# Expert tiles of 128 rows in place of 256 in a routed feed-forward after attention

## The chip, the cores and the metric

The kernel runs on one core of one Trainium2 chip. The metric is device time in microseconds (us). The profile gives one profiled execution of the kernel, whose span is counted from its first to its last recorded instruction. The engines are PE (matrix), PEld (PE's weight loads), DVE (vector), ACT (scalar), POOL (GpSimd) and SP (the sync engine, which here only issues transfers).

## The reference

Input are 32 sequences of 100 rows with 128 columns, 3200 rows ("tokens") in all.

```
x = x + attention(layernorm(x), ctx)         # 16 heads, causal, 100 keys in reach
z = layernorm(layernorm(x)) * g + b
probs = softmax(z @ rW + rb)                 # 8 experts
two best experts of each row, weights normalised to sum 1
y_e = gelu(z @ W1[e] + b1[e]) @ W2[e] + b2[e]     # 128 -> 256 -> 128
out = x + sum over the two experts of weight * y_e
```

So 6400 pairs of a row and an expert go through the second part, all in float32.

## The kernel before

The first part runs the attention in 8 groups of 4 sequences and routes each group when it is done: every row is written twice, once for each of its experts, into a list in device memory (`z_list`, 3200 places for each expert, 132 numbers a place: the 128 columns, the row's number and its weight). POOL writes these lists with indirect transfers (line 1222).

When all lists are complete, DVE makes a table of tiles (lines 1003 to 1038): for each tile its expert and its first row in the list. The number of tiles is fixed for the worst split over the experts: `TILES = (2 * TOK + NE * (TILE - 1)) // TILE`, which is 32 for `TILE` = 256. A tile is held with 128 rows on the partitions and `HALVES` = 2 halves.

Then the tiles run through the engines. Each engine has its own program, in order, written out for all tiles:

- SP: for tile i from 5 on, waits until tile i-5 has been weighed (`y_weighed`) and transposed, reads the tile's first row into a register (line 425), and issues the load of `z_in[i % 5]` from the list (line 426). There are 5 such buffers (`ZBUF`).
- PE: at step i transposes tile i+2 (line 595, waits for its load), computes the hidden layer of tile i+1 (line 603, 2 products), reads the expert's number of tile i into a register (line 610) and computes the second layer of tile i (line 615, 2 products for each half). In float32 each product is two instructions.
- ACT: copies tile i+2's transpose to `z_cols` with the layer norm's scale (line 757), and applies gelu to tile i+1 (line 765, twice).
- DVE: at step i makes the scatter addresses of tile i+2 (`y_at`, line 1047, waits for its load), reads its expert into a register and copies that expert's first-layer weights to `w_now` (line 1054, 258 columns); then adds the bias to tile i's result (`y_sum`, line 1062) and multiplies by the row weights (`y_out`, line 1067, which signals `y_weighed`).
- POOL: for each tile and half one indirect transfer of 128 rows from `y_out` to `y_list` (line 1266). There are 8 buffers of `y_out` and `y_at` (`YBUF`).

After the last of these scatters has landed, `y_list` is loaded back in row order (line 303), added to x (lines 1082, 1085) and stored (line 309).

The order on PE that the prediction speaks of:

```python
for i in range(-2, TILES):
    if i + 2 < TILES:
        turn_rows(i + 2)
    if 0 <= i + 1 < TILES:
        hidden(i + 1)
    if i >= 0:
        back(i)
```

Of the kernel before, what the change touches and what calls it, by code (L numbers as in the profile page):

```python
# [24 lines left out]
def xattn_moe_kernel(nc, x, ctx_1024, wq_t, bq, wk_t, bk, wv_t, bv, wo_t, bo,  # L25
                     ln_g, ln_b, r_w, r_b, w1, b1, w2, b2, out):
    B, T, C = x.shape
# [93 lines left out]


    TOK = B * T
    TILE, HALVES = 2 * C, 2
    PER_EXPERT = (TOK + TILE - 1) // TILE
    TILES = (2 * TOK + NE * (TILE - 1)) // TILE
    ROW, ROW_ID, ROW_W = C + 4, C, C + 1
# [1179 lines left out]
```

## Time and profile before

| | us |
|---|---|
| median of 3 runs | 426.39 (423.31 to 427.9) |
| profiled execution | 423.42 |
| its span | 421.8 |

The profiled execution is 1.6 us longer than its span and 3.0 us below the median of the runs. A chain in the profile is followed back from the last instruction to whatever released each step. Square brackets in a timeline hold how long the engine stood still ahead of an instruction, and what ended that; "issue" there means that nothing the profile shows ended it. "SPq" and "PEldq" are the queues of SP and PE, which read registers and issue.

### The profile page before, as it was taken

To read this page: it belongs to the slowest core of one execution; us is meant where nothing else is said; L and a number is where in the kernel's file an instruction comes from. 1 tells how busy PE (TensorE), PEld (TensorE's weight loads), DVE (VectorE), ACT (ScalarE), POOL (GpSimd) and SP (SyncE) were. 2 spreads that over 40 slices of the span, in tenths; PEclk is the share of its full clock that TensorE was granted. 3 is DMA by queue.
4 is the path that set the end of the run, shared out by engine and by line. 5 is a ranking of instruction groups with operands and counts; after the bars stand their busy time and mean duration, and the time that the engine had idled before them with its cause. 6 is when DMAs were issued, how large, how long until landed. Compare 5 with 4: busy or idle time off the path is not lost.

```text
span 421.8 us, 10022 instructions
## 1 busy us (share of the span) xinstructions
PE 305.2 (72%) x3288; PEld 215.4 (51%) x3288; DVE 249.1 (59%) x758; ACT 227.0 (54%) x531; POOL 220.1 (52%) x332
## 2 busy tenths in 40 slices
PE   2749889999998999999999994221099899882000
PEld 1325566666665666665565553211088788662000
DVE  1414547768796795887879865637236556442072
ACT  3336688887986877868867624020066566550000
POOL 6883101233318637358266485876317777777400
PEclk9999999999999998999999895555579999998555
DMA  3499989997976959857855010101124444331166
GB/s 103 139 240 235 257 195 280 245 327 179 258 220 162 287 152 231 232 133 214 214 163 155 2 43 10 30 25 33 42 66 106 100 113 105 100 94 33 26 245 195
DMA packets 61667, 63.16 MB, mean 150 GB/s; under 512 B 9793, under 2 KB 58437, under 8 KB 61617
## 3 DMA queue, kind: packets, MB, share of 16 engines
q1 hardware_dynamic: 52844, 52.98, 47.5%
q0 software_dynamic: 5120, 6.69, 5.3%
q10 hardware_dynamic: 3652, 2.86, 2.1%
q8 instruction: 27, 0.44, 0.5%
q14 instruction: 24, 0.19, 0.2%
HBM read 40.00 MB, written 23.40 MB: 150 GB/s over the span
## 4 chain that ended last, share of the span: by engine, by line
PE 29%; POOL 27%; issue 22%; DMA 11%; DVE 4%; ACT 2%; SPq 2%; ACTq 1%; POOLq 0%; DVEq 0%
POOL z_list L1222 15%; PE ps L603 5%; PE ps L615 5%; PE ps L508 4%; PE ps L448 4%; DMA z_in<-z_list 3%; DMA k_blk<-y_list 3%; PE ps L489 2%; POOL ln L1189 2%; POOL y_list L1266 2%; PE ps L595 2%; POOL ln L1197 2%; PE ps L492 2%; POOL x_all L1229 1%; DMA z_list<-rows_out,row_at 1%
## 5 line engine op out<-in xcount | busy, mean ns | idle before, releaser
L823 DVE TENSOR_REDUCE maxima<-ps 100x4 fp32r<-100x400 f32 x128 | 72.7, 568 | 62.2 <-PE ps L448 60.8
L678 ACT ACTIVATE probs<-ps 100x400 f32<-100x400 f32 x128 | 64.6, 504 | 42.6 <-PE ps L492 41.2
L1222 POOL DMA_INDIRECT z_list<-rows_out,row_at x64 | 64.9, 1013 | 21.1 <-issue 17.6
L448 PE MATMUL ps<-k_blk,q_rows 128*100 128x400 f32 x128 | 57.7, 451 | 11.5 <-DMA q_rows<-q_split 6.6
L672 ACT COPY ps<-causal 100x400 f32<-100x400 f32 x126 | 63.5, 504 | 4.2 <-DVE maxima L823 4.1
L1241 POOL TENSOR_TENSOR attn_t<-nd,r_den 128x200 f32<-128x200 f32 x16 | 9.8, 610 | 76.7 <-DVE r_den L841 76.7
L508 PE MATMUL ps<-probs,v_all 100*32 100x100 f32 x1024 | 49.6, 266 | 0.0
L489 PE MATMUL ps<-shifts,picks 116*100 116x400 f32 x128 | 48.6, 379 | 1.0 <-issue 1.0
L508 PE MATMUL ps<-probs,den_mask 100*32 100x100 f32 x1024 | 46.7, 255 | 0.0
L492 PE MATMUL ps<-q_blk,k_rows 128*100 128x400 f32 x128 | 45.4, 355 | 0.0
L757 ACT ACTIVATE z_cols<-ps,cols 128x256 f32<-128x256 f32 x32 | 18.0, 564 | 47.7 <-PE ps L595 47.7
L1266 POOL DMA_INDIRECT y_list<-cs_or_y,y_at x32 | 31.6, 987 | 23.3 <-DVE y_at L1047 15.4
L508 PEld LDWEIGHTS ps<-probs,v_all 100*32 100x32 f32 x1024 | 20.6, 109 | 35.9 <-issue 27.6
L448 PEld LDWEIGHTS ps<-k_blk,q_rows 128*100 128x100 f32 x128 | 22.0, 172 | 33.2 <-issue 14.9
L603 PE MATMUL ps<-z_cols,w_now 128*128 128x256 f32 x128 | 35.3, 400 | 3.2 <-issue 1.7
L1266 POOL DMA_INDIRECT y_list<-y_out,y_at x32 | 31.4, 980 | 9.8 <-issue 7.9
L615 PE MATMUL ps<-experts_w,hid 128*128 x256 | 35.1, 281 | 0.0
L615 PEld LDWEIGHTS ps<-experts_w,hid 128*128 128x128 f32 x256 | 32.5, 194 | 4.8 <-issue 3.3
L765 ACT ACTIVATE hid<-ps,w_now 128x256 f32<-128x256 f32 x64 | 26.9, 470 | 5.8 <-PE ps L603 5.6
L508 PEld LDWEIGHTS ps<-probs,den_mask 100*32 100x32 f32 x1024 | 28.5, 113 | 0.0
L595 PE MATMUL ps<-ident,z_in 128*128 128x128 f32 x64 | 13.8, 299 | 19.8 <-DMA z_in<-z_list 19.4
L603 PEld LDWEIGHTS ps<-z_cols,w_now 128*128 128x128 f32 x128 | 22.9, 199 | 6.6 <-issue 2.8
(181 smaller groups left out, 551.0 us busy)
## 6 DMA issues: line engine op xcount, KB each, us to landing
k_split<-k_part SPq DMA_DIRECT2D x32, 200.0 KB, 3.9
q_split<-q_part SPq DMA_DIRECT2D x32, 200.0 KB, 3.2
k_blk<-k_split SPq DMA_DIRECT2D x64, 100.0 KB, 3.4
q_rows<-q_split SPq DMA_DIRECT2D x16, 400.0 KB, 4.5
k_rows<-k_split SPq DMA_DIRECT2D x16, 400.0 KB, 4.1
q_blk<-q_split SPq DMA_DIRECT2D x64, 100.0 KB, 3.9
z_in<-z_list SPq DMA_DIRECT2D x32, 132.0 KB
x_all<-in_x SPq DMA_DIRECT2D x8, 200.0 KB
```

The source lines that it names most:

```text
L448: nc.tensor.matmul(bank, q_rows[:, n, b * T:(b + 1) * T], k_blk[:, n, :, b * T:(b + 1) * T], start=False, stop=True, skip_group_check=True ...
L489: nc.tensor.matmul(bank, picks[0:ST_ROWS, b], shifts[0:ST_ROWS, (s // BG) % 2].rearrange("p j t -> p (j t)"), start=True, stop=False)
L492: nc.tensor.matmul(bank, k_rows[:, n, b * T:(b + 1) * T], q_blk[:, n, :, b * T:(b + 1) * T], start=False, stop=True).then_inc(st_ready, 1)
L508: last = nc.tensor.matmul(ps[32 * j:32 * j + 32, BANK_ND + b // 2, at:at + T], lhs, probs[:, s % 4, j], start=(n == 0 and b % 2 == 0 and p ...
L603: nc.tensor.matmul(ps[:, BANK_HID + i % 2 * FC + f, 0:TILE], w_now[i % 3][:, f * C:(f + 1) * C], z_cols[i % 2][:], start=True, stop=True). ...
L615: last = nc.tensor.matmul(ps[:, BANK_Y + i % 2, h * C:(h + 1) * C], hid[i % 2][:, f, h * C:(h + 1) * C], experts_w[:, bass.ds(e, 1), W1_CO ...
L672: nc.scalar.copy(ps[0:T, BANK_S + s % 2, 0:NT], causal[:].bitcast(F32).rearrange("p j t -> p (j t)")).then_inc(bank_masked, 1)
L678: nc.scalar.activation(probs[:, s % 4].rearrange("p j t -> p (j t)"), ps[0:T, BANK_ST + s % 2, 0:NT], ACT.Exp).then_inc(exped, 1)
L765: nc.scalar.activation(hid[i % 2][:, f], ps[:, BANK_HID + i % 2 * FC + f, 0:TILE], ACT.Gelu, bias=w_now[i % 3][:, HF + f:HF + f + 1]).then ...
L823: nc.vector.tensor_reduce(maxima[:, N % 2, at:at + HS], ps[0:T, BANK_S + s % 2, 0:NT].rearrange("p (j t) -> p j t", j=HS), AX_X, ALU.max). ...
L1222: pool.indirect_dma_start(z_list, bass.IndirectOffsetOnAxis(row_at[:, BG * k + b:BG * k + b + 1], 0), rows_out[:, g % 2, k, b], None).then ...
L1266: pool.indirect_dma_start(y_list, bass.IndirectOffsetOnAxis(y_at[i % YBUF][:, h:h + 1], 0), y_out[i % YBUF][:, h], None, bounds_check=2 * ...
```

## The change

```diff
-    TILE, HALVES = 2 * C, 2
+    TILE, HALVES = C, 1
```

`C` is 128. All else follows from these two constants. `TILES` becomes 57 and `PER_EXPERT`, the most tiles that one expert can have, 25 in place of 13. A tile's load carries 66 KB in place of 132 KB, its transpose is one in place of two, its hidden layer has 128 columns in place of 256, its second layer 2 products in place of 4, the operations of ACT and DVE on its data have 128 columns in place of 256. What is done once a tile (the register reads on SP, PE and DVE, the copy of the expert's first-layer weights, the waits) is done 57 times in place of 32. There are 57 scatters of 128 rows in place of 64. The numbers of buffers and the order of the programs stay.

## Rows read from the trace of the kernel before

**Rows 1.** Busy time by stretch: stretch, length, PE, PEld, DVE, ACT, POOL, PE's clock, DMA share, GB/s

```profile
302.00:384.00 82.00, 71.79 (x448) 60.98 (x448) 40.91 (x128) 45.09 (x97) 53.16 (x54) 0.94 0.34 92
384.00:398.00 14.00, 0.00 (x0) 0.00 (x0) 0.00 (x0) 0.00 (x0) 9.78 (x10) 0.61 0.06 15
398.00:421.80 23.80, 0.00 (x0) 0.00 (x0) 11.07 (x16) 0.00 (x0) 0.00 (x0) 0.50 0.61 207
```

**Rows 2.** The chain that ended last, from the first load on: start, us, what

```profile
304.38 2.30 DMA z_in<-z_list
...
322.84 0.44 PE ps L595 x2
...
326.80 2.97 DMA z_in<-z_list
...
329.82 0.44 PE ps L595 x2
...
333.88 2.53 DMA z_in<-z_list
...
336.45 0.44 PE ps L595 x2
...
340.58 2.32 DMA z_in<-z_list
...
394.38 0.98 POOL y_list L1266
...
395.67 2.10 DMA y_list<-y_out,y_at
```

**Rows 3.** Timeline of one tile's round from its transpose: start, us, engine, operation

```profile
342.94 0.44 PE L595 MATMUL ps<-ident,z_in 128*128 128x128 f32 x2
342.99 0.42 DVE L1062 TENSOR_TENSOR y_sum<-ps,b_sb 128x256 f32<-128x256 f32 x1 [0.19 <-PE ps L615]
...
343.45 0.42 DVE L1067 TENSOR_TENSOR y_out<-y_sum,z_in 128x256 f32<-128x256 f32 x1
343.79 0.15 DVE L1047 TENSOR_TENSOR y_at<-z_in,invalid 128x2 uint32<-128x2 f32 x1
...
344.06 0.97 PEld L615 LDWEIGHTS ps<-experts_w,hid 128*128 128x128 f32 x8 [0.22 <-issue]
...
344.29 0.30 DVE L1054 COPY w_now<-experts_w 128x258 f32 x1 [0.35 <-issue]
```

**Rows 4.** PE's register reads, line 610: ns min/median/max, first and last start

```profile
L610 PEldq TENSOR_LOAD <-tile_expert x32: 295/307/507, 308.2 to 380.2; - x32
```

**Rows 5.** Timeline of another round, transpose and second layer

```profile
355.56 0.44 PE L595 MATMUL ps<-ident,z_in 128*128 128x128 f32 x2
...
356.83 0.97 PEld L615 LDWEIGHTS ps<-experts_w,hid 128*128 128x128 f32 x8 [0.33 <-issue]
```

**Rows 6.** Busy time by stretch, the first load of a tile: columns as above

```profile
304.20:305.00 0.80, 0.00 (x0) 0.00 (x0) 0.00 (x0) 0.00 (x0) 0.00 (x0) 0.50 0.69 168
```

**Rows 7.** Groups on DVE by shape: busy us, mean ns, idle us before them

```profile
L1062 DVE TENSOR_TENSOR y_sum<-ps,b_sb 128x256 f32<-128x256 f32 x32 | 13.5, 422 | 16.1 <-PE ps L615 15.6 <-issue 0.3
...
L1085 DVE TENSOR_TENSOR x_all<-x_all,k_blk 100x512 f32<-100x512 f32 x4 | 2.8, 693 | 0.4
```

**Rows 8.** Timeline, the start of the tiles

```profile
305.46 0.16 DVE L1047 TENSOR_TENSOR y_at<-z_in,invalid 128x2 uint32<-128x2 f32 x1 [7.35 <-DMA z_in<-z_list]
...
308.34 1.28 ACT L765 ACT_TABLE_LOAD   x1 [0.33 <-PE ps L603]
...
313.17 0.42 DVE L1067 TENSOR_TENSOR cs_or_y<-y_sum,z_in 128x256 f32<-128x256 f32 x1
```

**Rows 9.** Busy time by stretch, PE's clock around a fall: columns as above

```profile
236.00:240.00 4.00, 3.19 (x47) 1.99 (x45) 3.90 (x9) 2.90 (x6) 1.60 (x2) 1.00 0.00 0
240.00:244.00 4.00, 4.00 (x33) 3.15 (x32) 1.61 (x7) 1.02 (x3) 3.18 (x5) 0.57 0.07 17
360.00:364.00 4.00, 2.77 (x18) 1.95 (x17) 1.79 (x7) 1.90 (x4) 3.08 (x4) 1.00 0.28 81
```

## The prediction

> **What bounds the kernel now.** I read the busy time by stretch first, to see which part the change touches. The lists are done at about 302 us and nothing before that changes except the clearing of smaller stretches of the lists, which waits for nobody. From 302 to 384 us the 32 tiles run through PE, from 384 to 398 only POOL works, and the last 23.8 us load back, add and store [rows 1]. Only the middle 96 us can move. In them PE is busy 71.8 of 82 us and POOL 53.2, so PE seems to be the bound of the tiles and POOL of the end: at 384 us it is ten scatters behind, and a scatter starts every 1.29 us (394.38 to 395.67) [rows 1, 2]. A first look would therefore say: 57 scatters in place of 64, and 57 x 128 = 7296 rows in place of 8192, must gain.
>
> The chain of waits is read second, for what the tiles really wait on, and it shows a round. A load of a tile is issued (326.80), lands 2.97 us later, PE transposes that tile (329.82), and the next load on the chain goes out at 333.88, followed by a transpose at 336.45 and a load at 340.58 [rows 2]. There are five buffers, and the load of tile j goes out when tile j-5 has been weighed. On PE the transpose of tile j stands ahead of the second layer of tile j-2, so a late load holds up the result of j-2, and with it the load of j+3. One round is three tiles. The two whole rounds between the transposes at 322.84, 329.82 and 336.45 took 6.98 and 6.63 us, 2.2 to 2.3 us a tile. PE's own work for three tiles is nearly as long (71.8 us / 32 x 3 = 6.7), which is why the round is not seen in a table of busy times. It is seen on the chain, because the waiting transposes are every third one.
>
> The timeline is read third, for what a round consists of and which pieces go by the tile and not by its rows.
>
> **The round after the change.** From a transpose to the next load's issue it takes 3.96, 4.06 and 4.13 us (322.84 to 326.80, 329.82 to 333.88, 336.45 to 340.58) [rows 2], mean 4.05. Its pieces:
> - Transpose to second layer: 1.12 us in one round, with PE idle 0.22 us for nothing but its own queue, and 1.27 us in another, idle 0.33 [rows 3, 5]. So this piece is already set by the queue and not by the products: after it has issued the hidden layer, PE's queue must read the expert's number (307 ns, up to 507) and work it into an address [rows 4]. That read stays. Halving the hidden layer shortens work that runs beside it. I take 1.1 us after the change, a gain of 0.05 (0 to 0.25).
> - Second layer: four of eight pairs of weight load and product go. The eight weight loads took 0.97 us [rows 3], so 0.48 goes.
> - `y_sum` and `y_out`: 422 ns at 256 columns, 693 at 512, or 1.06 ns a column [rows 7]. 128 columns less are 0.135 us each, 0.27 for both.
> - SP's wake-up, its register read and the issue stay.
>
> That leaves 4.05 - 0.05 - 0.48 - 0.27 = 3.25 us.
>
> The load: four on the chain took 2.30, 2.97, 2.53 and 2.32 us, mean 2.53 [rows 2]. Of the first load the bytes moved from 304.20 to 305.00 at 168 GB/s, that is 0.80 us [rows 6]; the other 1.5 us of a load of 2.30 are there for any size. Half the bytes save 0.4, so 2.1 us. Bounds: nothing saved with 2.53, and the shortest, 2.30 - 0.4 = 1.9. With 0.04 us from landing to transpose the round is 5.4 us, or 1.80 us a tile. A tile of 128 rows at 1.80 us stands against 2.2 for 256.
>
> The row shows a load of which most does not depend on size. The Trainium skill, DMA: Bandwidth & Descriptors, "Anatomy of one DMA — SWDGE (gpsimd) path", puts a transfer at a fixed 2.0 us or so plus its bytes at 436 GB/s, for transfers issued by GpSimd, where this one is SP's. The trace agrees about the fixed part; by the page's rate 67 KB less would save 0.15 us and not 0.4, an estimate that would make the round 5.65 us and the time 4.5 us longer.
>
> **What lies beside it.** DVE's pass over one tile now is 0.46 + 0.34 + 0.50 + 0.30 = 1.60 us (`y_sum` 342.99, `y_out` 343.45, `y_at` 343.79, `w_now` 344.29 and its 0.30) [rows 3]; 0.27 less is 1.33. The copy of the weights and the register read ahead of it are not halved, but 1.33 is under 1.80: hidden, and at 57 x 1.33 = 76 us the next bound if the round were shorter. POOL at 1.29 us a scatter, one a tile, is hidden too. ACT's 45.1 us over 32 tiles are 1.41 a tile [rows 1] and get shorter. All 57 scatters now end with the tiles and not 14 us after them. The longer table (six passes over 456 numbers in place of 256, at 1.06 ns each 1.3 us, and smaller ones, under 2 us in all) is made while DVE would wait 7.35 us for the first load [rows 8, 7]; without that cover it would cost 2 us.
>
> **The sum.** The first tile's result ends at 313.6 us now (313.17 + 0.42). Its hidden and second layer run at half the columns, but gelu's table load of 1.28 us stays on that path [rows 8]; I take 2.4 us less (0 to 3.5), so 311.2. Tiles 0 to 54 are 18 rounds: 18 x 5.4 = 97.2, so 408.4. The last two wait for no load; I take 2.3 us for both (PE's 1.1 us and a little more), 410.7. Then about 0.25 us (my estimate, a wake-up) to POOL's start and 2.10 us from its start to landing, which is 395.67 to 397.77 now [rows 2]: 413.1. Against 397.8 that is 15.3 us more. The span becomes 437.1, the profiled execution 423.4 + 15.3 = 438.7, and the median, 3.0 us above that execution, 441.7. I say 441.
>
> **Rivals.**
> - No load is ever waited for, and DVE's pass is the bound: 311.2 + 56 x 1.36 + 2.35 = 389.7, 8 us earlier than now, 418 us, faster. For it speaks that POOL's 14 us tail does go. It decides in favour once a round is under 3 x 1.36 = 4.1 us; against it, the load and SP, DVE and PE's register read alone make 5.4, and the same round is seen at work before. Chance 0.08.
> - A load of 66 KB takes as long as one of 132 KB (2.53): 5.8 us a round, 18 x 0.4 = 7 us more, 449. Chance 0.17.
> - PE's clock falls to its lower level, 1.2 GHz. PE would stream about 1.0 us of 1.8. It held 2.4 GHz with PE busy 2.77 of 4 us at 360, but fell (0.57) behind a stretch with 3.19 of 4 busy at 236 [rows 9]. The halved work then costs double: 0.48 more for the second layer and 0.15 for transpose to second layer, 6.0 us a round, 452. TensorE: Matmul & The Clock Gate of the Trainium skill, "HAM oscillation — how this bites in real kernels", tells of short bursts of products between waits for transfers that are throttled again each time. Of the two rows above only the one at 236 goes that way. Chance 0.12.
> - Everything at its short end, 5.0 us a round: 432 to 436. Chance 0.15.
> - A round of 4.2 to 4.9 us, for instance if loads profit more from their size than the bytes show: 421 to 431, about as now. Chance 0.07.
>
> **How the numbers follow.** The forecast (436 to 446) has 0.41. The range, 430 to 452, adds the long load, the short end and half of the low clock, and leaves 0.2 out. About 1% (4.3 us) is what a measurement of this kernel tells from no change. Over 1% slower, above 430.7: 0.81. Within 1%: 0.09. Faster by over 1%: 0.10.
>
> **What would show it.** In the profile after, every transpose should be preceded by a wait for a load, 2.1 us from issue to arrival, with loads issued 1.80 us apart. PE should be idle for its queue some 0.5 us ahead of each second layer, since 0.6 us of products stand against 1.1. The last scatter should follow the last tile at once, POOL idle about 0.5 us between scatters. The first result should come at about 311 us, and the last 24 us should be as now. I am wrong if transposes don't wait for loads (then DVE or POOL sets the pace, near 1.3 us a tile), or if the second layer starts within 0.7 us of its transpose (then PE's queue reads ahead, and a round is 4.9).

## The result and the profile after

The median went from 424.85 us (4 runs, one more than the 426.39 above) to 439.73: 14.9 us slower, ratio 1.0336, 95% interval 1.0242 to 1.043. (One of the four runs after, 447.3 us, was disturbed and is left out of the ratio.) 441 had been predicted, within 430 to 452.

The profiled execution after has a span of 438.1 us, 16.3 more. In the busy time by stretch, with columns as in [rows 1]:

```profile
302.00:318.00 16.00, 11.77 (x60) 10.05 (x60) 5.77 (x26) 8.85 (x23) 3.95 (x4) 0.67 0.19 51
318.00:364.00 46.00, 35.91 (x227) 27.84 (x226) 23.95 (x102) 25.06 (x75) 24.44 (x26) 1.00 0.26 73
364.00:410.00 46.00, 36.81 (x228) 28.51 (x228) 23.82 (x101) 24.61 (x74) 25.50 (x26) 1.00 0.24 67
410.00:414.00 4.00, 0.00 (x0) 0.00 (x0) 0.56 (x2) 0.00 (x0) 2.05 (x2) 0.68 0.02 3
414.00:438.10 24.10, 0.00 (x0) 0.00 (x0) 10.99 (x16) 0.00 (x0) 0.00 (x0) 0.50 0.61 204
```

The 14 us in which POOL worked alone [rows 1] have shrunk to two scatters (410 to 414). But the tiles before that end 27 us later (the last `y_out` ends at 410.59 in place of 383.51), with no engine busy for more than about 80% and PE at 2.4 GHz (1.00) from 318 to 410 us. A time lost with every engine idle part of the time is a time of waits. The chain that ended last shows them:

```profile
298.68 2.42 DMA z_list<-rows_out,row_at
...
313.20 1.76 DMA z_in<-z_list
...
315.01 0.33 PE ps L595
...
318.22 1.82 DMA z_in<-z_list
...
320.08 0.33 PE ps L595
...
321.92 0.30 DVE y_sum L1062
...
323.28 3.26 DMA z_in<-z_list
...
326.59 0.34 PE ps L595
```

Against [rows 2] a round (transpose to the transpose three tiles on) is 5.07 us where it was 6.5 to 7.0 (315.01 to 320.08), and 6.51 with a slow load. Halving the rows took a quarter off the round, not half, and there are 57 tiles in place of 32. From the first scatter's start (311.4) to the last (411.7) it is 100.3 us for 56 steps, 1.79 us a tile. The lists had landed 1.0 us earlier than in the execution before (298.68 + 2.42), which is not the change's.

Where a single tile spends its time shows in the timeline of one round and the next; bracketed is the wait ahead:

```profile
349.86 0.29 DVE L1062 TENSOR_TENSOR y_sum<-ps,b_sb 128x128 f32<-128x128 f32 x1 [0.27 <-issue]
350.18 0.29 DVE L1067 TENSOR_TENSOR y_out<-y_sum,z_in 128x128 f32<-128x128 f32 x1
350.39 0.15 DVE L1047 TENSOR_TENSOR y_at<-z_in,invalid 128x1 uint32<-128x1 f32 x1
...
351.03 0.30 DVE L1054 COPY w_now<-experts_w 128x258 f32 x1 [0.48 <-issue]
...
351.43 0.29 DVE L1062 TENSOR_TENSOR y_sum<-ps,b_sb 128x128 f32<-128x128 f32 x1
...
351.94 0.33 PE L595 MATMUL ps<-ident,z_in 128*128 128x128 f32 x1 [0.65 <-DMA z_in<-z_list]
...
352.93 0.52 PEld L615 LDWEIGHTS ps<-experts_w,hid 128*128 128x128 f32 x4 [0.40 <-issue]
```

From the transpose (351.94) to the second layer's weight load (352.93) 0.99 us pass, where [rows 3] have 1.12 with twice the products between. And the sums of waits over the whole stage (waiting instruction, what it waited for, total us, times, longest):

```profile
PEld ps L595 <- DMA z_in<-z_list: 30.0, 28, 17.4
DVE w_now L1054 <- issue: 28.7, 57, 0.9
PEld ps L615 <- issue: 22.3, 55, 0.9
```

55 of 57 second layers wait on PE's own queue, 0.4 us each, and every copy of the weights waits on DVE's, for 0.5 us: both are behind a register read. But only 28 of 57 transposes wait for their load, where the forecast had every one. That raises the question whether the load is really what sets the pace.

### The profile page after: what moved, and what is told of

Same layout as the page of the kernel before. It is cut to its first block, busy times and chain, and to the rows that moved or that the text cites. A ratio compares the mean times of both kernels' runs of the same rounds, so it can differ in the third digit from the quotient of the medians.

```text
span 438.1 us, 10938 instructions
## 1 busy us (share of the span) xinstructions
PE 316.1 (72%) x3353; PEld 219.8 (50%) x3353; DVE 263.5 (60%) x858; ACT 240.3 (55%) x606; POOL 213.1 (49%) x325
## 4 chain that ended last, share of the span: by engine, by line
POOL 31%; issue 23%; PE 16%; DMA 15%; SPq 7%; DVE 4%; ACT 1%; POOLq 0%; DVEq 0%; ACTq 0%
POOL z_list L1222 14%; DMA z_in<-z_list 7%; PE ps L615 5%; PE ps L603 3%; DMA v_all<-y_list 3%; DMA q_rows<-q_split 2%; SPq L329 2%; PE ps L508 2%; SPq L350 2%; POOL ln L1189 2%; PE ps L595 2%; POOL ln L1197 2%; PE ps L448 2%; SPq L425 2%; POOL x_all L1229 1%
## 5 line engine op out<-in xcount | busy, mean ns | idle before, releaser
L757 ACT ACTIVATE z_cols<-ps,cols 128x128 f32<-128x128 f32 x57 | 26.1, 457 | 64.8 <-PE ps L595 63.5
L615 PE MATMUL ps<-experts_w,hid 128*128 x228 | 41.0, 304 | 12.0 <-issue 9.5
L1266 POOL DMA_INDIRECT y_list<-cs_or_y,y_at x29 | 28.4, 979 | 37.2 <-DVE y_at L1047 30.1
L615 PEld LDWEIGHTS ps<-experts_w,hid 128*128 128x128 f32 x228 | 30.6, 195 | 22.3 <-issue 22.3
L603 PE MATMUL ps<-z_cols,w_now 128*128 128x128 f32 x228 | 38.1, 292 | 1.9 <-issue 1.8
L765 ACT ACTIVATE hid<-ps,w_now 128x128 f32<-128x128 f32 x114 | 35.4, 363 | 3.6 <-PE ps L603 3.3
L1266 POOL DMA_INDIRECT y_list<-y_out,y_at x28 | 27.5, 984 | 19.9 <-DVE y_at L1047 13.7
L595 PE MATMUL ps<-ident,z_in 128*128 128x128 f32 x57 | 18.2, 320 | 24.7 <-DMA z_in<-z_list 23.8
L1054 DVE COPY w_now<-experts_w 128x258 f32 x57 | 16.9, 297 | 28.7 <-issue 28.7
L603 PEld LDWEIGHTS ps<-z_cols,w_now 128*128 128x128 f32 x228 | 31.5, 200 | 3.9 <-issue 3.4
```

The source lines that it names most:

```text
L603: nc.tensor.matmul(ps[:, BANK_HID + i % 2 * FC + f, 0:TILE], w_now[i % 3][:, f * C:(f + 1) * C], z_cols[i % 2][:], start=True, stop=True). ...
L615: last = nc.tensor.matmul(ps[:, BANK_Y + i % 2, h * C:(h + 1) * C], hid[i % 2][:, f, h * C:(h + 1) * C], experts_w[:, bass.ds(e, 1), W1_CO ...
L765: nc.scalar.activation(hid[i % 2][:, f], ps[:, BANK_HID + i % 2 * FC + f, 0:TILE], ACT.Gelu, bias=w_now[i % 3][:, HF + f:HF + f + 1]).then ...
L1266: pool.indirect_dma_start(y_list, bass.IndirectOffsetOnAxis(y_at[i % YBUF][:, h:h + 1], 0), y_out[i % YBUF][:, h], None, bounds_check=2 * ...
```

## The experiments

"Stage" is the time from the landing of the last list row to the landing of the last result row, both from the chain of the profiled execution (95.7 us before, 112.7 after). "A tile" is last minus first scatter start over the number of steps. Each ratio is to runs of the kernel before taken beside that kernel; their medians lay between 423.1 and 424.9 us, so a difference of 2 us between two rows of the table says little by itself.

| kernel | median us | ratio to before, 95% interval | stage us | a tile us |
|---|---|---|---|---|
| 128 rows, as changed | 439.73 | 1.0336, 1.0242 to 1.043 | 112.7 | 1.79 |
| + eight load buffers | 433.21 | 1.0172, 1.0127 to 1.0217 | 106.0 | 1.67 |
| + PE reads ahead | 433.18 | 1.0198, 1.0144 to 1.0251 | 103.6 | 1.63 |
| + both | 420.95 | 0.9932, 0.9887 to 0.9976 | 93.5 | 1.45 |
| + both and DVE's read moved | 419.12 | 0.9813, 0.9743 to 0.9884 | 89.6 | 1.38 |
| DVE's read moved, alone | 444.99 | 1.0478, 1.0385 to 1.0572 | 119.3 | 1.91 |
| loads of double size | 447.05 | 1.0545, 1.0438 to 1.0651 | 120.9 | 1.93 |
| 256 rows, eight load buffers | 425.3 | 1.001, 0.9973 to 1.0047 | 95.0 | |
| 256 rows, all three edits | 425.83 | 1.0026, 0.9993 to 1.0059 | 96.9 | |
| 256 rows, half of the scatters | 406.38 | 0.9609, 0.9516 to 0.9701 | 79.7 | |

**Take the load off the path: eight buffers.**

```diff
-    ZBUF, YBUF = 5, 8
+    ZBUF, YBUF = 8, 8
```

> 128-row tiles with eight load buffers in place of five; nothing else. Theory (the round through the load sets the pace, 1.75 us a tile): the load of tile j waits for tile j-8, six tiles of slack in place of three, so no transpose waits for a load any more. Then DVE's pass is next: in the changed kernel, from one y_sum to the next without a wait, 349.86 to 351.43, it takes 1.57 us. 56 x (1.75 - 1.57) = 10 us less than 439.7: about 429. Rival (the register reads in PE's and DVE's queues set the pace and the waits for loads are only what is left over): no change, 438 to 441.

6.5 us under the changed kernel. The load was on the path: behind the first two tiles no transpose waits for one any more. But the gain is smaller than the theory's 10, and the bound that took over is not DVE's pass alone. Its waits, and one loop in its timeline:

```profile
PEld ps L595 <- DMA z_in<-z_list: 18.1, 2, 17.2
```

```profile
355.61 0.30 DVE L1054 COPY w_now<-experts_w 128x258 f32 x1 [0.48 <-issue]
...
355.98 0.52 PEld L603 LDWEIGHTS ps<-z_cols,w_now 128*128 128x128 f32 x4 [0.21 <-issue]
...
356.92 0.52 PEld L615 LDWEIGHTS ps<-experts_w,hid 128*128 128x128 f32 x4 [0.41 <-issue]
...
357.77 0.29 DVE L1062 TENSOR_TENSOR y_sum<-ps,b_sb 128x128 f32<-128x128 f32 x1 [0.25 <-PE ps L615]
...
358.10 0.29 DVE L1067 TENSOR_TENSOR cs_or_y<-y_sum,z_in 128x128 f32<-128x128 f32 x1
...
358.31 0.15 DVE L1047 TENSOR_TENSOR y_at<-z_in,invalid 128x1 uint32<-128x1 f32 x1
...
358.94 0.30 DVE L1054 COPY w_now<-experts_w 128x258 f32 x1 [0.48 <-issue]
```

The hidden layer of a tile starts 0.07 us after the copy of its weights ends. PE's read and the second layer of the tile before follow, then DVE's result of that one, and only then, behind DVE's read, the copy for the tile two further on. From copy to copy (355.61 to 358.94) it is 3.33 us for two tiles, 1.67 a tile, which is what was measured. Both register reads lie on this loop. PE's own order of work is nearly as long, though. On the chain its second layers start at 353.59, 355.20, 356.92, 358.51 and 360.23 us: steps of 1.60 us, and of 1.72 where the hidden layer waits for the copy (the 0.21 above). So PE's queue with its read would take about 1.60 us a tile by itself, and the loop with DVE adds 0.06.

**Take PE's read off the path.** It moves ahead of the wait for the load:

```diff
             for i in range(-2, TILES):
+                e = expert_of(i) if i >= 0 else None
                 if i + 2 < TILES:
                     turn_rows(i + 2)
...
-                    back(i)
+                    back(i, e)
```

> 128-row tiles, five load buffers; PE reads the expert's number of tile i ahead of the transpose of tile i+2 in place of behind the hidden layer of tile i+1. Theory (the read lies on the round between the load's arrival and the second layer): transpose to second layer falls from 1.0 us to about 0.65, 18 rounds x 0.35 = 6.3 us less: about 433, with DVE's pass (1.57 x 3 = 4.7 us) just under the round that is left. Rival (PE's queue is busy all the time and its sum of work counts, not its place): no change, 438 to 441.

433.2 us, as the theory had it. (The interval of this ratio just overlaps that of the changed kernel; the stage is 9.1 us shorter.) The chain of this kernel shows the second layer directly behind the hidden layer:

```profile
353.49 0.33 PE ps L595
353.82 0.46 PE ps L603 x4
354.28 0.46 PE ps L617 x4
...
354.87 0.30 DVE y_sum L1065
```

From the transpose's start it is 0.79 us to the second layer (353.49 to 354.28), in place of 0.99, and 1.38 to `y_sum`, in place of 1.84 (320.08 to 321.92 in the changed kernel's chain): 0.46 us less a round, where 0.35 was expected, because the second layer itself is shorter too (0.46 in place of 0.71). Transposes wait for loads again, 44 of 57. The read is just as long here (302 ns median in both kernels): where PE waits for a load anyway it no longer shows on the chain.

**Both, as a test of the loop of two tiles.**

> 128-row tiles, eight load buffers, PE's read ahead of the transpose; DVE's read where it was. With eight buffers alone a tile took 1.67 us though no load was waited for. New theory: what was left is a loop of two tiles through the copy of the weights: w_now ends, hidden layer 0.07 later, second layer 0.94 later (PE's read between them), y_sum 0.85, y_out 0.33, y_at 0.21, w_now of two tiles on 0.63, its copy 0.30: 3.33 us, 1.67 a tile. With PE's read moved 0.45 goes: 1.45 a tile, 56 x (1.75 - 1.45) = 17 us under 439.7: about 423. Rival (DVE's own pass of 1.57 us was the bound): 429, as with the buffers alone or a little better, and the gain of all three lay in DVE's read.

1.45 us a tile was worked out, and 1.45 was measured (312.1 to 393.3 over 56). The rival's 1.57 us falls. But that the loop is the bound is not shown by it, as DVE's rows in this kernel tell:

```profile
350.03 0.29 DVE L1065 TENSOR_TENSOR y_sum<-ps,b_sb 128x128 f32<-128x128 f32 x1
...
351.20 0.30 DVE L1057 COPY w_now<-experts_w 128x258 f32 x1 [0.48 <-issue]
...
351.48 0.29 DVE L1065 TENSOR_TENSOR y_sum<-ps,b_sb 128x128 f32<-128x128 f32 x1
```

DVE waits here for nothing but its read, and its own pass takes 1.45 us. (The 1.57 held 0.12 us more between `w_now` and `y_sum`: 0.40, here 0.28.) PE is no less full: busy 9.4 to 9.8 of every 10 us from 330 to 380, its transposes 1.42 us apart on the chain (345.68 to 357.02, 8 steps). The loop, worked out at 1.45, DVE's pass and PE's own order of work now lie so close together that this run can't tell which of them sets the pace. What it shows is that the wait for the load and PE's read together held the changed kernel at 1.79.

**DVE's read moved, alone.** Between `y_sum` and `y_out` its queue waits anyway, but `y_out` starts later and with it the next load:

```diff
                                         ).then_inc(y_summed, 1)
+                if i + 3 < TILES:
+                    experts_at[i + 3] = expert_of(i + 3)
                 dve.wait_ge(y_summed, i + 1)
```

> 128-row tiles, five load buffers; only DVE's read of the expert is moved to between y_sum and y_out. It makes DVE's pass shorter but y_out later (with all three edits y_out started 0.66 to 0.72 us after y_sum in place of 0.33). Theory (the round through the load and y_out sets the pace): 0.35 us more in each of 18 rounds, 6 us slower than 439.7: about 446. Rival (DVE's pass or its loop with PE sets the pace): the same or faster, 434 to 440.

5.3 us slower than the changed kernel. The two rows give the delay, 0.66 us from one start to the other where the rows of the changed kernel above have 0.32 (349.86 to 350.18):

```profile
336.25 0.29 DVE L1063 TENSOR_TENSOR y_sum<-ps,b_sb 128x128 f32<-128x128 f32 x1 [1.10 <-PE ps L615]
...
336.91 0.29 DVE L1070 TENSOR_TENSOR y_out<-y_sum,z_in 128x128 f32<-128x128 f32 x1 [0.37 <-DVE y_sum L1063]
```

0.12 us more a tile is 0.36 a round, the delay. PE's clock was below 1.00 in some of this stage (0.89 from 350 to 380), but the delay is there at full clock too: on the chain, one clean round takes 5.42 us from landing to landing (316.16 to 321.58, clock 1.00), 0.35 more than the 5.07 of the changed kernel. (The intervals of the two ratios overlap, so the clean round is the firmer evidence.) An edit that shortens an engine's pass makes the kernel slower: the round through the load explains that, the rivals don't.

**All three.**

> 128-row tiles with eight load buffers, PE's read ahead of the transpose, and DVE's read of the expert moved to between y_sum and y_out, where DVE's queue waits for y_sum anyway. Theory: no load is waited for, DVE's pass falls from 1.57 to about 1.38 us, PE's queue needs about 1.3, POOL's scatters 1.29: 56 x (1.75 - 1.38) = 21 us less, about 419, 1 to 2% faster than the kernel with 256 rows (424.9). Floor by the scatters: 414. Rival (PE's queue sets the pace whatever the order of its work): 429 or more.

With the load off the path the same edit of DVE helps: 419.1 us, and the fastest complete kernel here, 1.9% under the kernel with 256 rows (1.2 to 2.6%). 1.38 us a tile stands against 1.29 for a scatter. PE is busy 9.4 to 9.6 of every 10 us from 330 to 380 and DVE waits for its results again, so PE's own order of work is the likely bound now; no run takes it away.

**The price of a load's bytes.**

```diff
-                sp.dma_start(z_in[i % ZBUF][:], z_list[bass.ds(row, TILE)].rearrange("(h p) c -> p h c", p=C)
+                sp.dma_start(z_in[i % ZBUF][:], z_list[bass.ds(row, TILE)].rearrange("(h p) c -> p h c", p=C).to_broadcast([C, 2, ROW])
```

> 128-row tiles, five load buffers; each load reads its 128 rows twice, 132 KB in place of 66, into a buffer of double size of which the second half is never used. It prices the bytes of a load by themselves. Theory (the bytes moved for 0.8 us at 132 KB, so 66 KB are 0.4 us, and the load lies on the round of three tiles): up to 18 x 0.4 = 7 us more than 439.7, 444 to 447. Rival 1 (0.15 us for 66 KB): 442. Rival 2 (loads are not on the path any more): no change.

7.3 us more, 0.14 a tile. That is what 0.4 us a load would cost, but the loads' own time moved less. First this kernel, then the changed one (last number: median us from issue to landing):

```profile
z_in<-z_list SPq DMA_DIRECT2D x57, 132.0 KB, 2.2
```

```profile
z_in<-z_list SPq DMA_DIRECT2D x57, 66.0 KB, 2.0
```

The median load is 0.2 us longer, which over 18 rounds is 3.6 us. The loads on the chain, 16 here and 14 in the changed kernel, took 2.52 and 2.22 us in the mean: 0.3 longer, 5.4 us. This execution also had PE's clock below 1.00 in part of the stage (0.83 from 350 to 370, 0.91 from 380 to 416), so the rest can't be put down to bytes. At 1.00, from 318 to 350, two clean rounds on its chain took 5.37 and 5.34 us (transposes at 329.43, 334.80 and 340.14) beside 5.07 and 5.17 in the changed kernel (315.01 to 320.08, 370.99 to 376.16). So 66 KB more cost 0.2 to 0.3 us a round, some 4 to 5 of the 7.3 us; where the rest comes from is open. By the fit in the Trainium skill, DMA: Bandwidth & Descriptors, "Anatomy of one DMA — SWDGE (gpsimd) path", which is for transfers issued by GpSimd, 66 KB would cost 0.15 us, an estimate. The loads here, which SP issues, show 0.2 to 0.3, and the measurement decides. The prediction also said that the trace agrees with the Trainium skill about a fixed part of 2.0 us. It does not for these loads: the shortest on the chain of the changed kernel took 1.76 us in all.

**The kernel with 256 rows: what sets its end.**

> The kernel with 256 rows, with eight load buffers in place of five. Theory (its loads are waited for, but the 64 scatters at 1.29 us set its end): the tiles may finish a few us earlier, the scatters run on to the same moment; no change, 421 to 429. Rival (the round through the load bounds that kernel's end too): 4 us or more faster, under 421.

No change. Its waits for loads are real (10 transposes before, 2 with eight buffers), but what is behind them absorbs the gain. The scatters of the kernel before (ns min/median/max, first and last start) say what that is:

```profile
L1266 POOL DMA_INDIRECT y_list<-cs_or_y,y_at x32: 977/978/1092, 314.5 to 385.4; - x32
L1266 POOL DMA_INDIRECT y_list<-y_out,y_at x32: 977/978/1047, 325.0 to 395.7; - x32
```

From the first to the last it is 63 steps of 1.29 us, the same as between the last two, where POOL waits for nothing but its queue. So POOL ran without a pause from its first scatter on and set the pace of the whole stage, not only of its end as the prediction had it. Its 53.2 us of 82 hide that, because they leave out the 0.3 us of its queue between any two scatters and begin 12 us ahead of the first. A tile of 256 rows costs two scatters, 2.58 us: that, and not the 2.2 us of a round, is what 1.80 us for 128 rows stands against.

> The kernel with 256 rows, scattering only the first half of each tile: 32 scatters in place of 64. It leaves half of the results out (y_list is cleared ahead of the tiles, behind the attention's loads). Theory (the 64 scatters set that kernel's end): the 14 us in which only POOL works go, and the waits for its buffers from 356 us on; the last tile's y_out at 383.5 us plus 2.4 is 12 us earlier than now, so 409 to 413. Rival (the tiles set the end): 2 us at most, 421 to 424.

```diff
-                for h in range(HALVES):
+                for h in range(1):
                     pool.indirect_dma_start(y_list, ...
```

16.7 us faster, more than expected (406.4 us, where 409 to 413 was). In its chain the last scatter starts at 379.38 us, in place of 395.67 [rows 2]:

```profile
379.38 2.12 DMA y_list<-y_out,y_at
```

The 64 scatters set the end of that kernel, and the tiles' own waits for scatter buffers, which go as well, may be the rest (not tried by itself).

> The kernel with 256 rows and all three edits (eight load buffers, PE's read ahead of the transpose, DVE's read between y_sum and y_out), to see whether the gain of the three edits needs the smaller tiles. Theory (64 scatters at 1.29 us set its end): no change, 419 to 427 beside 423 to 425. Rival (the three edits help either tile size, and the smaller tiles are no part of the gain): 418 or less.

No change either, with all three edits. So the smaller tiles are part of the gain of the best version: they cut the scatters from 64 to 57, and pay once a tile takes little longer than a scatter: 56 steps of 1.38 us are 77 us, 63 of 1.29 are 81.

## Why the prediction came out as it did

- The round through the load as the bound: right, shown by eight buffers (faster) and by DVE's edit (slower, by its 0.36 us a round). Its pieces came out: 3.25 us from a transpose to the next load's issue, and 3.21 and 3.20 were measured (315.01 to 318.22, 320.08 to 323.28). Its sum gave 1.80 us a tile, and 1.79 was measured, though not as equal rounds of 5.4: clean ones took 5.07, one with a slow load 6.51. From the first result to the last 99.5 us were forecast; it was 100.05 (310.54 to 410.59).
- That 441 lies so near to 439.7 is luck in part. From the landing of the lists to that of the last result 111.0 us were forecast and 112.7 measured. Against that stand the lists, 1.0 us earlier, and the 3.0 us put on top for the median, which in the changed kernel lies 0.1 us under its profiled execution (439.82).
- What goes by the tile and not by its rows: right in kind. PE's read kept transpose to second layer at 1.0 us; 1.1 had been taken. Moving that read gave 6.5 us.
- "Every transpose should be preceded by a wait for a load": wrong. 28 of 57 are. The part that fails is "What lies beside it": DVE's pass was put at 1.33 us and called hidden. Its rows hold 1.57 us (349.86 to 351.43), and 1.45 where DVE waits for no data, of which 0.64 lie between `y_at` and `w_now`, not 0.50. More than that, the prediction never adds up PE's own order of work with its read, about 1.60 us a tile, and doesn't have the loop that PE and DVE form through the copy of the weights, 1.67. With a clean round of 5.07 us, 1.69 a tile, these bounds are almost equal, and slow loads now and then probably make 1.79 of it. That explains the gains: eight buffers take away the round and leave 1.67; PE's read lies on the round and on the loop, and moving it shortens both; so each alone gives 6.5 us and the two together 18.8.
- The load: 2.0 us median against 2.1, and 2.2 in the mean on the chain (1.76 to 3.26). The sum came out, but the saving of 0.4 us by the bytes was set against four loads of the chain, which shows the late ones, and 66 KB are worth 0.2 to 0.3.
- The first result came 2.1 us sooner after the lists than before, 2.4 had been taken. The last scatter did not follow the last tile at once: it started 1.16 us after the last result (410.59 to 411.75), behind the scatter before it, where 0.25 had been taken. The end behind the last scatter stayed, as said. POOL's idle time between scatters is 0.8 us, not 0.5: the 0.5 is 1.80 less 1.29, and leaves out the 0.3 us of POOL's queue.
- The low clock did not happen in the changed kernel from 318 us on: 1.00 in both stretches of 46 us, with PE busy 78 to 80% by the profile's count.
- The faster rival (418 us) needed loads that are never waited for and DVE's pass as the bound. Eight buffers alone, its condition, gave 433 us, so its price was wrong. That the kernel with the two reads moved as well came to 419 is a coincidence: it took edits that the rival doesn't name, and the likely bound there is PE's order of work, not DVE's pass.

## What to carry to other kernels

Ahead of making tiles smaller, list for each engine what is done once a tile whatever its size, register reads first. Add up each engine's own order of work with its reads, and follow each piece through the loops of semaphores too: a loop's length divided by the tiles in it is the pace. A chain that shows every third tile waiting names one loop; look for the next one before counting the gain of removing it. A busy share says little of an engine whose queue takes time between any two operations: POOL, at 53 of 82 us, never paused once it had begun. A wait that is hidden by a slower engine (the scatters here) comes to light when the change relieves that engine.

## What the runs showed of the hardware

- What a register read costs depends on its place. On PE its load takes 302 ns median; between hidden and second layer it brings the way from one start to the other to 0.94 us (355.98 to 356.92 with eight buffers), and ahead of the wait for the load that way is 0.46 us (353.82 to 354.28). The Trainium skill, DMA: Bandwidth & Descriptors, "Latency and other measured facts", gives such a read a floor of about 600 ns and tells that the compiler unrolls to spread it. The 302 ns measured here are half of that, and the measurement decides; putting the read where the queue waits anyway gained 6.5 us.
- PE's clock can fall in such a stage. With DVE's read moved alone it was 1.00, then 0.66 for some 4 us, after a stretch with PE busy 7.07 of 10 us (columns as in [rows 1]):

```profile
340.00:350.00 10.00, 7.07 (x47) 5.57 (x47) 4.84 (x23) 4.88 (x15) 5.19 (x6) 1.00 0.25 63
350.00:354.00 4.00, 3.71 (x21) 3.53 (x21) 1.29 (x6) 2.30 (x7) 1.37 (x2) 0.66 0.24 66
```

  What it cost there can't be read from one run: `y_sum` starts were 1.91 us apart from 318 to 350, at full clock, as they were over the whole stage.
